# Graph attention on one core: a head's mixing in three parts over three slots instead of two over two

**Profile.** The page is one execution under the profiler, slowest core; times in us unless marked ns, Lnnn a source line. Parts: engine busy times, 40 slices in busy tenths (PEclk is TensorE's granted clock), DMA queues, the critical chain, the costliest instruction groups (busy, mean ns, idle before and its releaser), DMA issues.

```text
span 4090.7 us, 115459 instructions
## 1 busy us (share of the span) xinstructions
PE 3519.6 (86%) x45184; PEld 2617.1 (64%) x45184; DVE 2854.2 (70%) x3757; ACT 2411.9 (59%) x3368; POOL 1880.8 (46%) x2104
## 2 busy tenths in 40 slices
PE   8999999999757888888887888888788888888885
PEld 6888888888645556665665666566566656666654
DVE  3333333333278898888888888788788888889991
ACT  2222222222166777776777777677677777777782
POOL 0000000000034666666666666666666666667665
PEclk9999999999878998888888888888888888889898
DMA  6565656565575776766676767676667666777661
GB/s 209 185 192 184 200 175 200 175 200 176 174 160 130 171 174 161 175 163 158 162 173 147 177 161 171 149 176 163 158 164 175 161 161 161 174 167 170 156 142 54
DMA packets 367025, 683.33 MB, mean 167 GB/s; under 512 B 167552, under 2 KB 167552, under 8 KB 333696
## 3 DMA queue, kind: packets, MB, share of 16 engines
q1 hardware_dynamic: 366464, 675.95, 65.0%
HBM read 474.48 MB, written 201.33 MB: 165 GB/s over the span
## 4 chain that ended last, share of the span: by engine, by line
PE 33%; issue 16%; DVE 12%; POOL 9%; ACT 2%; DMA 1%; DVEq 0%; POOLq 0%; SPq 0%; ACTq 0%
PE score L624 14%; PE mixed L640 10%; PE mixed L655 8%; DVE prob L755 5%; DVE prob_t L765 5%; POOL row_inv L546 2%; PE mixed L652 2%; DVE stats L772 1%; POOL prob L554 1%; POOL z L573 1%; ACT prob L680 1%; POOL att L561 1%; POOL att_lo L565 1%; POOL mask L539 1%; DMA prob_t<-in_adj_dram 1%
## 5 line engine op out<-in xcount | busy, mean ns | idle before, releaser
L624 PE MATMUL score<-k_part,q_part 64*128 64x512 f32 x6144 | 997.1, 464 | 511.2 <-DVE neg_max L755 488.9
L755 DVE CUSTOM_DVE_ANT_0 prob<-score,mask 128x1024 f32<-128x1024 f32 x1024 | 1210.8, 1220 | 258.1 <-PE score L624 195.9
L765 DVE STREAM_TRANSPOSE prob_t<-prob 128x1024 f32<-128x1024 f32 x1024 | 1212.7, 1223 | 130.1 <-POOL prob L554 129.9
L680 ACT ACTIVATE prob<-prob,neg_max 128x1024 f32<-128x1024 f32 x1024 | 1165.9, 1139 | 81.2 <-DVE neg_max L755 79.6
L624 PEld LDWEIGHTS score<-k_part,q_part 64*128 64x128 f32 x6144 | 625.1, 214 | 829.0 <-DVE neg_max L755 557.0
L640 PE MATMUL mixed<-prob_t,v_block 32*64 32x256 f32 x32768 | 961.6, 381 | 2.5 <-DVE prob_t L765 2.5
L686 ACT ACTIVATE prob<-prob,row_inv 128x1024 f32<-128x1024 f32 x512 | 590.6, 1154 | 503.0 <-POOL row_inv L546 503.0
L640 PEld LDWEIGHTS mixed<-prob_t,v_block 32*64 32x64 f32 x32768 | 736.5, 133 | 208.1 <-issue 104.7
L546 POOL TENSOR_TENSOR row_inv<-row_sum,neg_one 128x2 f32<-128x2 f32 x512 | 360.4, 704 | 891.7 <-ACT prob L680 891.7
L224 ACT ACTIVATE out_qk<-bank,bias_qk 128x512 fp32r<-128x512 f32 x256 | 176.2, 689 | 807.8 <-PE bank L184 794.7
L554 POOL TENSOR_SCALAR prob<-prob,row_inv 128x1024 f32<-128x1024 f32 x512 | 577.1, 1127 | 90.2 <-POOL row_inv L546 90.2
(11 more groups left out here) (47 smaller groups left out, 3250.9 us busy)
## 6 DMA issues: line engine op xcount, KB each, us to landing
qk_all<-out_qk SPq DMA_DIRECT2D x256, 512.0 KB, 2.8
k_part<-qk_all SPq DMA_DIRECT2D x256, 512.0 KB, 7.9
v_block<-v_all SPq DMA_DIRECT2D x512, 256.0 KB, 6.8
q_part<-qk_all SPq DMA_DIRECT2D x256, 256.0 KB, 6.1
adj_in<-in_adj_dram SPq DMA_DIRECT2D x120, 512.0 KB, 6.8
x_raw<-in_x_t_dram SPq DMA_DIRECT2D x32, 1024.0 KB, 7.2
v_all<-out_v SPq DMA_DIRECT2D x512, 64.0 KB, 1.7
x_res<-in_x_dram SPq DMA_DIRECT2D x128, 256.0 KB, 7.4
```

The lines of the kernel that those rows point to most:

```text
L624: last = nc.tensor.matmul(score[e][:, cols], q_part[rows, u % 2, a, s * P:(s + 1) * P], k_part[rows, u % 2, c, cols], start=n == 0, stop=n ...
L680: nc.scalar.activation(part, part, ACT.Exp, bias=neg_max[:, t % RING, e:e + 1], scale=-1.0, accum_out=row_sum[:, t % RING, e:e + 1]).then_ ...
L755: nc.vector.tensor_tensor_reduce(out=prob[:, t % RING, e, :], in0=score[e][:, :], in1=mask[:, par ^ (t // STEPS), t % T + T * e, :], scale ...
L765: nc.vector.transpose(prob_t[:, u % 2, :, e, t % T, :], prob[:, t % RING, e, :].rearrange("p (j c) -> p j c", j=FJ)).then_inc(turned, 1)
```

**Timings so far.**

| what | value |
|---|---|
| median of 3 runs | 4088.99 us (4085.67 to 4091.46) |
| profiled execution, time / span | 4092.45 us / 4090.7 us |
| busy TensorE / VectorE / ScalarE / GpSimd, whole span | 86% / 70% / 59% / 46% |
| 2000 to 2500 us: busy TensorE / VectorE / ScalarE / GpSimd | 420.1 / 430.4 / 374.2 / 326.2 us |
| the same, granted TensorE clock | 0.88 |
| 2000 to 2500 us: VectorE transpose waits for GpSimd's normalised tile | 18.4 us, 22 times |
| 2000 to 2500 us: TensorE scores wait for VectorE's maxima | 77.4 us, 23 times |
| starts of the scores of a head, slots 2, 3, 0, 1, 2 | 2043.23, 2048.01, 2055.40, 2060.64, 2065.87 us |
| starts of the reciprocals (GpSimd) of the slots 0 of two heads in a row and the next | 2145.91, 2167.55, 2190.26 us |
| VectorE, a pair of masked copies; a pair of transposes; moments | 2.30; 2.37; 0.65 + 0.18 us |
| ScalarE, normalising | 1.15 us |
| clip of the projection | 0.60 us |
| two copies out of `mixed`, 64x1024 | 1.02 us each |
| scores of a slot, at full clock | 1.66 us |
| mixing of 8 column pairs | 3.71 us |
| GpSimd in slot 0: residual; mask in two steps | 1.29 us; 1.03 + 1.05 us |

**Task.**

```python
q = (x @ Wq + bq).reshape(16, 1024, 8, 64)      # k and v alike
logits = einsum('bqhd,bkhd->bhqk', q, k) / sqrt(64)
attn = softmax(where(adj > 0, logits, -1e9))
out = einsum('bhqk,bkhd->bqhd', attn, v).reshape(16, 1024, 512)
y = layernorm(x + relu(out @ Wo + bo))
```

**Modification.** The 16 column pairs of a head's mixing are cut at 6 and 12, so that slots 0, 1 and 2 of the next head hold 6, 6 and 4 of them. The two copies out of `mixed` move from slot 2 to slot 3, still both between the exponentials of the two tiles. The projection, in slot 3 as before, now waits for the copies of the head just mixed. GpSimd's addition of the odd halves moves from slot 2 to slot 0 of every second head, ahead of that slot's residual and mask. The loads of v are issued two slots later.

```diff
--- before.py
+++ after.py
@@ -320,8 +320,9 @@
     STEPS = UNITS * T
     TILES = 2 * STEPS
     PAIRED = FJ // 2
-    CHUNKS = 2
-    CW = PAIRED // CHUNKS
+    CUTS = (0, 6, 12, 16)
+    CHUNKS = len(CUTS) - 1
+    PIECES = 2
     AHEAD = 2
     RING = 2
     Z_RING = 2
@@ -509,7 +510,7 @@
                 u, e = (t + 6) // T, (t + 6) % T
                 if e < 2 and there(b, u, UNITS) and not (b is FIRST and u < 2):
                     load_qk(b, u, e)
-                u, e = (t + 2) // T, (t + 2) % T
+                u, e = t // T, t % T
                 if e < 2 and there(b, u, UNITS) and not (b is FIRST and u < 1):
                     load_v(b, u, (2 * e, 2 * e + 1))
                 for n in masks_of(b, t, -2):
@@ -556,7 +557,7 @@
 
             def add_odd(b, par, g):
 
-                until(pool, halves_kept, b, 2 * UNITS, 4 * (g + 1))
+                until(pool, halves_kept, b, PIECES * UNITS, 2 * PIECES * (g + 1))
                 part = att[:, par ^ (g // PAIRS & 1), g % PAIRS, :]
                 nc.gpsimd.tensor_tensor(part, part, att_odd[:, :], ALU.add).then_inc(att_kept, 1)
 
@@ -595,7 +596,7 @@
                     invert(b, t + 1)
                     normalise(b, t + 1)
                 g = t // (2 * T) - 1
-                if t % (2 * T) == 2 and there(b, g, PAIRS):
+                if t % (2 * T) == T and there(b, g, PAIRS):
                     add_odd(b, par, g)
                 for o in outs_of(b, t, -2):
                     split_low(b, par, o)
@@ -631,8 +632,8 @@
                 if c == 0:
                     until(pe, v_in[u % 2], b, UNITS // 2 * KB * 16, (u // 2 + 1) * KB * 16)
                     until(pe, turned, b, TILES, (u + 1) * 2 * T)
-                    until(pe, halves_kept, b, 2 * UNITS, 2 * u)
-                for j in range(c * CW, (c + 1) * CW):
+                    until(pe, halves_kept, b, PIECES * UNITS, PIECES * u)
+                for j in range(CUTS[c], CUTS[c + 1]):
                     for i in range(KB):
                         rows = slice(i * BLK, (i + 1) * BLK)
                         for odd in range(2):
@@ -647,7 +648,8 @@
                 if b is FIRST and o == 0:
                     pe.wait_ge(wo_lo_done, 2)
                 until(pe, att_lo_done, b, QT, o + 1)
-                until(pe, halves_kept, b, 2 * UNITS, 2 * (out_slot(o) // T if b is not LAST else min(out_slot(o) // T, UNITS)))
+                u = out_slot(o) // T - 1
+                until(pe, halves_kept, b, PIECES * UNITS, PIECES * (u + 1) if there(b, u, UNITS) else PIECES * UNITS)
                 parts, w = (att_hi, att_lo), (wo_hi, wo_lo)
                 nc.tensor.matmul(outp, ones[:, :], bias_pad[:, :], start=True, stop=False)
                 terms = [(a, c, g) for a, c in TERMS for g in range(PAIRS)]
@@ -685,17 +687,18 @@
                 part = prob[:, t % RING, 1, :]
                 nc.scalar.activation(part, part, ACT.Copy, scale=row_inv[:, t % RING, 1:2]).then_inc(normed[1], 1)
 
-            def keep_halves(b, par, u):
-                if b is FIRST and u == 0:
-                    act.wait_ge(wo_lo_done, 2)
-                until(act, part_mixed, b, UNITS * CHUNKS, (u + 1) * CHUNKS)
-                if u % UNITS == 0:
-                    until(act, att_lo_done, b, QT, (u // UNITS - 1) * QT)
-                if u % 2 == 0:
+            def keep(b, par, u, odd):
+
+                if odd == 0:
+                    if b is FIRST and u == 0:
+                        act.wait_ge(wo_lo_done, 2)
+                    until(act, part_mixed, b, UNITS * CHUNKS, (u + 1) * CHUNKS)
+                    if u % UNITS == 0:
+                        until(act, att_lo_done, b, QT, (u // UNITS - 1) * QT)
+                if odd == 1 and u % 2 == 0:
                     until(act, att_kept, b, PAIRS, u // 2)
-                nc.scalar.activation(att_part(par ^ (u // UNITS & 1), u % HEADS), mixed_part(0), ACT.Copy
-                                     ).then_inc(halves_kept, 1)
-                nc.scalar.activation(odd_part(u % HEADS), mixed_part(1), ACT.Copy).then_inc(halves_kept, 1)
+                to = odd_part(u % HEADS) if odd else att_part(par ^ (u // UNITS & 1), u % HEADS)
+                nc.scalar.activation(to, mixed_part(odd), ACT.Copy).then_inc(halves_kept, 1)
 
             def split_high(b, par, o):
                 until(act, att_kept, b, PAIRS, (o // QT + 1) * PAIRS)
@@ -718,8 +721,10 @@
                 if there(b, t + 1, STEPS):
                     exponential(b, t + 1, 0)
                 u = t // T - 1
-                if t % T == 2 and there(b, u, UNITS):
-                    keep_halves(b, par, u)
+                keeping = t % T == CHUNKS and there(b, u, UNITS)
+                if keeping:
+                    keep(b, par, u, 0)
+                    keep(b, par, u, 1)
                 for o in outs_of(b, t, 1):
                     clip(b, o)
                 if there(b, t + 1, STEPS):
```

**Outcome.** New time over old: 1.0146, so slower.

The kernel takes 4148.99 us (4146.06 to 4159.03, 4 runs) against 4090.22 us (4085.67 to 4097.95, 4 runs) before: a ratio of 1.0146, 95% interval 1.0123 to 1.0169. It is slower by 59 us, or 1.5%. The profiled execution took 4147.85 us.

A forecast was written before the change was run, and what follows sets the result against it. A chain through three engines was taken to set the pace, with VectorE not the limit. Heads of 21.3 and about 24.3 us make a pair 45.6 against 44.35; 64 pairs add 80 us, giving 4168 us, range 4090 to 4235.

The forecast's parts named there:

- The ring: Attention stage: two exponentials, reciprocal, ScalarE's normalising and the next exponentials set the pace, at least 4.25 us a slot.
- The addition: GpSimd's addition of the odd halves, 2.40 us, ahead of residual and mask: interval to next reciprocal grows from 5.44 to 7.8 us.
- No gain from lighter slots 0 and 1: TensorE's work there falls from 5.23 to about 4.4 us, but the 5.44 us interval is GpSimd's and stays.
- The copies' interval: Slot with the two copies between two exponentials: still 6.6 us between reciprocals, one slot later.
- TensorE's clock behind the gap: Projection and clip interval: 4.9 us at TensorE's high level, 6 if not; after about 2.8 us idle, 5.0 to 5.7 expected.
- The pair: Two heads, one with the addition: 45.6 us against 44.35 before, +1.25 us.
- The number of pairs: The extra time per two heads was counted for 64 pairs, giving +80 us for the kernel.
- The other side: TensorE keeps its high level, half the addition finds slack: pair about 43.6 us, kernel about 4040 us; faster given 0.13.

**Why the prediction was right.**

The main cause of the slower kernel: GpSimd's addition of the odd halves, 2.40 us once in two heads, was moved from a slot where GpSimd had slack into the slot where its residual and mask already hold up the next reciprocal. Moved alone, with nothing else changed, it takes the kernel before from 4092.44 to 4216.21 us (ratio 1.0303). Cut short in the changed kernel, it takes 4148.99 to 4017.54 us; cut short in the kernel before, it changes nothing (4091.71 against 4092.44 us).

Slower by about 2% was forecast, 4168 us with a range of 4090 to 4235; 4148.99 us was measured, 1.46% slower. The direction and the mechanism held, and two errors of size partly cancelled: the cost per pair was put 0.60 us too low, and it was counted for all 64 pairs, which was too many. That the total came out within 20 us is partly luck. Point by point:

- **The ring.** The pace was read as a chain: two exponentials, reciprocal, normalising, the next exponentials, 4.25 us at the least. Measured in the slot with slack: 4.22 us. Right, though the durations named for it (twice 1.14, 0.70 and 1.15 us) add up to 4.13 only; the rest was not accounted for.
- **The addition.** The interval behind it was put at 7.8 us instead of 5.44. The trace after the change has two reciprocals that start at 2108.54 and 2116.34, 7.80 us apart, and 7.80 us again when the addition was moved by itself. Right.
- **No gain from lighter slots 0 and 1.** They had filled TensorE for 5.23 us, and the scores and the mixing of 6 column pairs (1.66 and 2.85 us) now fill it for about 4.4 us, as forecast, but in slot 0 the reciprocals stay 5.45 us apart in the head without addition, because residual and mask stand between them on GpSimd. Right.
- **The copies' interval, mis-sized.** 6.6 us was put down for the slot with the two copies out of PSUM. It measured 6.84 and 7.11 us in the two heads shown, and over the 42 ordinary pairs 14.01 us for the two, 0.81 more than put down. The timeline after the change shows the exponential ahead of the copies waiting 0.54 us for VectorE's maximum. Just before, VectorE makes the moments (mean and variance) of a finished tile (0.65 + 0.18 us) between the transposes and the masked copies. The copies used to come one slot earlier, where the slot in front had been stretched by the mask, and they did not meet this: before the change that exponential had no wait. No run moves the moments, so this cause is read from the traces and not tested.
- **TensorE's clock behind the gap, mis-sized a little.** 5.0 us was expected for the interval with projection and clip in the head without the addition, 5.7 in the other. The heads shown have 4.85 and 6.00, but over the ordinary pairs they average 4.96 and 5.42 us, 0.32 less in a pair than expected. After a gap of 5.31 us the scores took 2.93 us, after one of 2.80 us 1.66 us. The granted clock of the two stretches (columns: stretch, its length, then each engine's busy time, PEclk, DMA share, GB/s):

```profile
2100.20:2101.80 1.60, 1.60 (x12) 1.02 (x12) 1.60 (x2) 1.55 (x3) 0.00 (x0) 1.00 1.18 250
2124.20:2127.00 2.80, 2.80 (x12) 1.79 (x12) 2.19 (x2) 2.78 (x4) 0.00 (x0) 0.50 1.02 222
```

  Full clock is 2.4 GHz, half of it 1.2 GHz. The Trainium skill's page "TensorE: Matmul & The Clock Gate", Part 1, says that these are the two states and that idleness leads to the lower one. The trace agrees as far as the two states go, 1.00 behind the 2.80 us gap and 0.50 behind the 5.31 us gap. The length of the gap alone does not settle it here, since other scores of the same trace, at 2146.67 us, took 2.93 us behind a gap of 2.81 us. From 1300 to 4000 us 42 groups of scores came behind a gap of 2.7 to 2.9 us, and 18 of them took over 2.2 us; behind gaps over 4 us all 54 did.
- **The pair.** +1.25 us was forecast; ordinary pairs measured +1.85 us (44.24 to 46.09). Too small by 0.60: the copies' intervals were put 0.81 too low, the projection's 0.32 too high, and the pair before was taken as the 44.35 us of one pair where the average is 44.24.
- **The number of pairs, the step that failed.** The sum was multiplied by all 64 pairs. Of the 47 pairs between the 8th and the 55th addition 42 are ordinary and gave 42 x 1.85 = 78 us. The other five hold the turn of the program's loop over two graphs, and there a pair fell from 53.8 to 49.4 us, 22 us in all. That makes the 55 us by which the profiled spans differ (4146.0 - 4090.7). The first seven pairs (-4.5 us), the last nine (+4.4) and the two ends (+4.3 and -4.2) add nothing. In the first seven and the last nine the rest of the change gave back about as much as the addition took: with the addition cut short in the changed kernel they take 16 and 18 us less. At the turns the addition took nothing: with it cut short those five pairs take 6 us more, not less, by the two traces. Why the change shortened them stays open.
- **The other side.** A kernel near 4040 us was named for the case that TensorE keeps its high level and half of the addition finds slack. The first half came true in part. With the addition cut short in both kernels, 4091.71 and 4017.54 us, score groups slower than 2.2 us fell from 112 of 476 to 57 of 470 in the traces from 1300 to 4000 us. From 2000 to 2500 us the granted clock rose from 0.88 to 0.93; in the changed kernel with the whole addition it was 0.92. The second half does not hold: on GpSimd's queue in slot 0 there was no slack at all.

The gain that the change did bring, 74 us, is thus real and is outweighed by the 131 us of the addition. How it splits between the cut in three, the copies beside the projection and the later loads of v was not measured. What the traces show is where it lies. From the kernel before to the changed kernel with the short addition, an ordinary pair falls from 44.24 to 43.61 us: the projection's two intervals lose 1.46 us, and the copies' two take 0.77 of it back. That is 26 us over 42 pairs, a third of the whole. The first seven pairs fall from 308.9 to 288.6 us, the five with a turn of the loop by 16 us and the last nine by 14.

One sentence of the Trainium skill bears on the addition. Its page "GPSIMD Engine Reference", section 4.1 "Engine selection", calls GpSimd about two times slower than VectorE for elementwise operations with two inputs and near line rate with one. No run here does one operation on both engines, so that ratio is not shown. What the traces show is GpSimd alone, 2.40 us for the two-input addition of 128x1024 and 1.12 us for the one-input normalising of the same size. Whether the addition would be cheaper on VectorE was not tried.

**What to carry to other kernels.**

Work that is off the critical path is only off it in its slot. Before moving a piece of it, read in the timeline how much idle time that engine has before the next operation that others wait for: about 2 us of idleness in the old slot (2.05 us with the addition cut short there) hid the 2.40 us addition but for 0.07 us, and none in the new slot put the next reciprocal 2.36 us later. When a change has several parts, a copy of each kernel with the suspected part nearly emptied separates its cost from what the rest brings, here +131 and -74 us. And a cost per round is multiplied by the rounds that behave so: look for the odd ones, at the start and at the turns of the program's loop, first.

**What the runs showed of the hardware.**

At the turn of the loop over two graphs (a body of 64 slots), VectorE stands without waiting for anything that the profile shows ("issue"), every 363 us or so in the kernel before, 8.69 to 9.09 us in each of the five turns. One of them:

```profile
2215.61 1.23 DVE L755 CUSTOM_DVE_ANT_0 prob<-score,mask 128x1024 f32<-128x1024 f32 x1 [8.86 <-issue]
```

And the kernel after, where it is 3.14 to 5.82 us and in two of the five turns ScalarE has such a gap as well, which overlaps VectorE's:

```profile
2222.77 1.23 DVE L760 CUSTOM_DVE_ANT_0 prob<-score,mask 128x1024 f32<-128x1024 f32 x1 [4.26 <-issue]
...
2225.11 1.15 ACT L682 ACTIVATE prob<-prob,neg_max 128x1024 f32<-128x1024 f32 x1 [3.69 <-issue]
```

The 8.86 us became 4.26 us although the loop was left as it was and only the order and the waits of the work in it changed. With the addition cut short in the changed kernel the five gaps are 5.82 to 8.98 us, and with the addition alone moved in the kernel before 9.75 to 10.14 us. What the engines do in that time the profile does not tell, and it was not tested.
